# Reordering the entry to the FFN in a fused cross-attention and FFN kernel

## The diff under test

TensorE issues the row transposes of pair 0 before the MLP product of its step, `fc` of r = 1 one step earlier, into the tile of r = 0 (`ps_low[1]`, behind the GELU of r = 0), and `hidden_t` of r = 0 behind it; and `proj` of r = 0 ahead of the row transposes of pair 2. `fc` of r = 2 now waits for VectorE's last read of `ps_low[0]`. Statistics of pair 1 are taken in step 13 and not 14, those of pair 2 in step 15 and not 17; GpSimd normalises pair 1 in step 14 and not 15, and pair 2 in step 16 and not 17. ScalarE copies the transposes of pair 0 earlier in step 15. Of the last MLP item VectorE first does the read of PSUM (L905), then `low_half` of r = 0 and `centre` of r = 1, and only then the item's statistics.

```diff
@@ -275,6 +275,9 @@
         T_FFN = B + ROUNDS * STEPS
 
 
+        def fc_out(r, rt):
+            return ps_low[1 if r == 0 else rt]
+
         def mlp_out(r, b):
             return ps_low[0][:, b % 2] if r == ROUNDS - 1 else ps_low[b % 2][:, 0]
 
@@ -438,7 +441,7 @@
                 if rt == 0:
                     rstd_g(2 * b - 1, 1)
                 else:
-                    if last is None:
+                    if last is None and b > 0:
                         apply_f(b + 2, u)
                     rstd_g(2 * b, 0)
                     pool.wait_ge(xf_ready, 2 * b + 2)
@@ -465,9 +468,9 @@
                 if t == 0 and not last and s < 2:
                     ln_coef(pool, lni, B - 2 + s, s)
                 if last:
-                    if s in (STEPS - 3, STEPS - 1):
-                        k = (s - STEPS + 3) // 2
-                        apply_f(k, k)
+                    if s in (STEPS - 3, STEPS - 2, STEPS):
+                        k = (STEPS - 3, STEPS - 2, STEPS).index(s)
+                        apply_f(k, k % 2)
                     norm_coefs(t, s, last)
                 if it := item(t, s, 3 if last else 4, last):
                     r, half, b = it
@@ -559,7 +562,7 @@
                 act.wait_ge(f1_ready, 2 * r + 2)
                 if not early(r):
                     act.wait_ge(gc_done, r - 1)
-                act.activation(Gf[:, rt], ps_low[1 - rt][:].rearrange("p h n -> p (h n)"), ACT.Gelu,
+                act.activation(Gf[:, rt], fc_out(r, rt)[:].rearrange("p h n -> p (h n)"), ACT.Gelu,
                                accum_out=gsum[:, rt:rt + 1]).then_inc(gelu_done, 1)
 
             def square(r, rt):
@@ -596,7 +599,6 @@
                     for j in range(J2):
                         act.activation(lnb_out[:, j], ps_low[1][:, 1, D:2 * D], ACT.Copy).then_inc(lnb_copied, 1)
                 if s == STEPS - 1:
-                    copy_high(0, 0)
                     gelu(0, 0)
                 if s == STEPS:
                     square(0, 0)
@@ -622,6 +624,8 @@
                 if it := item(t, s, 0, last):
                     r, half, b = it
                     copy_xt(act, ring(r, half, b), b % 2)
+                if last and s == STEPS - 1:
+                    copy_high(0, 0)
                 if s < 2 and t == 0 and not last:
                     ln_apply(act, lni, B - 2 + s, s, Y[:, B - 2 + s], XH[:, B - 2 + s], xq_ready)
                 if s in (3, 4) and t == 0 and not last:
@@ -826,23 +830,26 @@
             def before_tail(s):
                 if s == STEPS - 1:
                     low_parts(0, 0)
+                    stats_f(2, 0)
                 if s == STEPS:
                     centre(0, 0)
+                if s == STEPS + 1:
+                    low_parts(1, 1)
+
+            def behind_drain(s):
+                if s == STEPS + 1:
+                    low_half(0, 0, 0)
+                    low_half(0, 0, 1)
+                    centre(1, 1)
 
             def into_ffn(s):
                 if s in (LEAD, LEAD + 1):
                     shift_x(s - LEAD + 5)
                 if s == LEAD + 4:
                     shift_x(B - 1)
-                if s in (STEPS - 4, STEPS - 2):
-                    k = (s - STEPS + 4) // 2
+                if s in (STEPS - 4, STEPS - 3):
+                    k = s - STEPS + 4
                     stats_f(k, k)
-                if s == STEPS + 1:
-                    low_parts(1, 1)
-                    low_half(0, 0, 0)
-                    low_half(0, 0, 1)
-                    stats_f(2, 0)
-                    centre(1, 1)
 
             def rounds(t, s, last):
                 head = t == 0 and s < LEAD and not last
@@ -906,6 +913,8 @@
                         if fold:
                             ternary_below(part, cut)
                         ln = lnp
+                    if last:
+                        behind_drain(s)
                     dve.wait_ge(low_read, 2 * n + (2 + 2 * RING))
                     bn_rows(dve, ln, b, S[:, b])
                     if fold:
@@ -1030,14 +1039,16 @@
                 if isinstance(r, int) and r == 0:
                     pe.wait_ge(low_read, 2 * (T_FFN - B) + 2 * RING)
                     pe.wait_ge(lnb_copied, 3)
-                elif isinstance(r, int) and r == 1:
-                    pe.wait_ge(low_read, 2 * T_FFN + 2 * RING)
+                elif r == 1:
+                    pe.wait_ge(gelu_done, 1)
                 else:
                     pe.wait_ge(gelu_done, r - 1)
+                    if r == 2:
+                        pe.wait_ge(low_read, 2 * T_FFN + 2 * RING)
                 for h in range(2):
                     parts = [(c, part) for c in range(C2) for part in (XTh, XTl)]
                     for k, (c, part) in enumerate(parts):
-                        last = pe.matmul(ps_low[1 - rt][:, h], part[:, u, c, rt * P:(rt + 1) * P],
+                        last = pe.matmul(fc_out(r, rt)[:, h], part[:, u, c, rt * P:(rt + 1) * P],
                                          WfT[:, c, h * HALF:(h + 1) * HALF], start=(k == 0), stop=(k == 3))
                     last.then_inc(f1_ready, 1)
 
@@ -1066,9 +1077,9 @@
             def ffn(b, u, rt, last=None):
                 r = 2 * b + rt
                 fc(b, u, r, rt)
-                if isinstance(r, int) and r == 2:
+                if r == 2:
+                    proj(0, 0)
                     rows_t(2, 0)
-                    proj(0, 0)
                     hidden_t(1, 1)
                     return
                 hidden_t(r - 1, 1 - rt)
@@ -1093,9 +1104,8 @@
                     fc(0, 0, 0, 0)
                 if s == STEPS:
                     rows_t(1, 1)
-                if s == STEPS + 1:
+                    fc(0, 0, 1, 1)
                     hidden_t(0, 0)
-                    fc(0, 0, 1, 1)
 
             def rounds(t, s, last):
                 if it := item(t, s, 0, last):
@@ -1106,6 +1116,8 @@
                         pe.wait_ge(xm_ready, r * B + (b + 1))
                     pe.wait_ge(t_copied, ring(r, half, b) + 1)
                     blocks_t(pe, ps_t[b % 2], XH[:, b])
+                if last and s == STEPS - 1:
+                    rows_t(0, 0)
                 if it := item(t, s, 1, last):
                     r, half, b = it
                     n = ring(r, half, b)
@@ -1115,8 +1127,6 @@
                         product(pe, side(ps_mid[b % 2]), KT[:, b], XT[:, b % 2]).then_inc(mid_ready, 1)
                     else:
                         product(pe, side(ps_mid[b % 2]), W1g, XT[:, b % 2]).then_inc(mid_ready, 1)
-                if last and s == STEPS - 1:
-                    rows_t(0, 0)
                 for r, half, b in staged(t, s, LOW, last):
                     n = ring(r, half, b)
                     ps = ps_low[b % 2]
```

## The program it belongs to

```python
k, v = ln(x) @ wk + bk, ln(x) @ wv + bv                 # x: the context here
for _ in range(3):
    prev = slots
    q = ln(slots) @ wq + bq
    attn = softmax(k @ q.T * 16) + 1e-8
    attn = attn / attn.sum(axis=1)
    slots = (attn.T @ v) @ wu + bu + prev
    h = ln(slots) @ w1 + b1
    slots = gelu(h) @ w2 + b2 + slots
    slots = ln(slots + cond)
x = x + slots
h = gelu(layernorm(x) @ ternary(W_fc).T)                # 256 -> 1024
x = x + layernorm(h, ln_w, ln_b) @ ternary(W_proj).T    # 1024 -> 256
```

## Where the time went without the edit

| what | value |
|---|---|
| median of 3 runs | 337.73 us |
| the profiled execution, its time and its span | 337.5 us, 335.7 us |
| TensorE busy (share of the span) | 315.6 us (94%) |
| VectorE, ScalarE, GpSimd busy | 278.6, 228.0, 217.2 us |
| TensorE busy, 259 to 263 us from the start | 0.53 of 4.00 us |
| TensorE busy, 273 to 300 us from the start | 27.00 of 27.00 us |
| copy of transposes by ScalarE (L351), mean of one | 592 ns |
| granted TensorE clock over the span | 0.994 |

### Profiler output for the unedited kernel

The page is one execution under the profiler, slowest core; times in us unless marked ns, Lnnn a source line. Parts: engine busy times, 40 slices in busy tenths (PEclk is TensorE's granted clock), DMA queues, the critical chain, the costliest instruction groups (busy, mean ns, idle before and its releaser), DMA issues. The chain is left out here.

```text
span 335.7 us, 6155 instructions
## 1 busy us (share of the span) xinstructions
PE 315.6 (94%) x1758; PEld 259.8 (77%) x1758; DVE 278.6 (83%) x816; ACT 228.0 (68%) x502; POOL 217.2 (65%) x417
## 2 busy tenths in 40 slices
PE   8999999999999989999998999999986799999995
PEld 7888887888888868888877777787862577777774
DVE  4699968899899889999999999977779478888763
ACT  2369985967467867776588764776655497777871
POOL 3269965266689754557987646668766888566331
PEclk9999999999999999999999999999999799999999
DMA  8998000000000000000000000000000000000001
GB/s 284 326 309 365 6 1 0 2 0 1 3 0 0 3 1 0 2 1 1 2 0 0 3 0 2 2 1 0 2 0 0 1 34 33 32 31 2 34 31 62
DMA packets 5312, 13.24 MB, mean 39 GB/s; under 512 B 672, under 2 KB 672, under 8 KB 4896
## 3 DMA queue, kind: packets, MB, share of 16 engines
q1 hardware_dynamic: 4160, 10.88, 8.9%
q10 hardware_dynamic: 1120, 1.98, 1.6%
HBM read 10.76 MB, written 2.10 MB: 38 GB/s over the span
## 5 line engine op out<-in xcount | busy, mean ns | idle before, releaser
L284 DVE BATCH_NORM_STATS2 stats<-S 128x6 f32<-128x256 f32 x112 | 42.1, 417 | 9.7 <-DMA S<-ctx 3.5
L335 PE MATMUL ps_mid<-XT,KT 128*128 128x256 f32 x192 | 46.1, 383 | 3.8 <-ACT XT L351 3.8
L335 PE MATMUL ps_low<-V,PR 128*128 128x257 f32 x192 | 46.4, 384 | 1.1 <-DVE PR L867 0.9
L335 PE MATMUL ps_low<-wn,GT 128*128 128x256 f32 x192 | 45.6, 380 | 1.0 <-ACT GT L655 1.0
L335 PE MATMUL ps_mid<-XT,wt 128*128 128x256 f32 x192 | 45.6, 380 | 0.8 <-ACT XT L351 0.7
L335 PEld LDWEIGHTS ps_low<-V,PR 128*128 128x128 f32 x192 | 35.8, 190 | 8.5 <-DVE PR L867 3.7
L652 ACT ACTIVATE PR<-ps_mid,nmax 128x256 f32<-128x256 f32 x48 | 22.4, 472 | 29.2 <-DVE nmax L877 29.1
L302 POOL TENSOR_TENSOR lnm_ab<-lnm_mv,mhalf 128x2 f32<-128x2 f32 x24 | 17.4, 727 | 37.2 <-DVE lnm_mv L292 37.2
L335 PEld LDWEIGHTS ps_mid<-XT,KT 128*128 128x128 f32 x192 | 34.6, 190 | 8.9 <-ACT XT L351 5.2
L335 PEld LDWEIGHTS ps_low<-wn,GT 128*128 128x128 f32 x192 | 36.1, 190 | 6.6 <-ACT GT L655 1.8
L335 PEld LDWEIGHTS ps_mid<-XT,wt 128*128 128x128 f32 x192 | 34.7, 190 | 5.1 <-ACT XT L351 1.2
(11 more groups left out here) (126 smaller groups left out, 697.7 us busy)
## 6 DMA issues: line engine op xcount, KB each, us to landing
S<-ctx SPq DMA_DIRECT2D x8, 256.0 KB, 3.7
X<-x SPq DMA_DIRECT2D x8, 256.0 KB, 3.5
out<-X SPq DMA_DIRECT2D x8, 256.0 KB, 2.0
rowv<-rows SPq DMA_DIRECT2D x1, 1920.0 KB, 10.0
wf<-w_fc_t SPq DMA_DIRECT2D x1, 1024.0 KB, 11.9
wf<-w_proj_t SPq DMA_DIRECT2D x1, 1024.0 KB, 13.8
wt<-w_tr ACTq DMA_DIRECT2D x1, 512.0 KB, 4.3
wn<-w_nat ACTq DMA_DIRECT2D x1, 512.0 KB, 5.4
```

Source lines behind the costliest of these rows:

```text
L284: dve.bn_stats(ln.st[:, at, j, 0:6], tiles[:, j]).then_inc(ln.stats_done, 1)
L335: last = pe.matmul(dst(m), lhs_t[:, c, m * P:(m + 1) * P], rhs[:, c, 0:n], start=(c == 0), stop=(c == 1))
```

## A guess before measuring

The prediction took TensorE to bound the kernel: 8.3 us to be had less 4.6 us of new idle time, about 3.7 us, put at 4 us for overlap. It forecast 333.7 us, range 331.2 to 336.0.

## Measured

Run time stayed within half a per cent, down by 0.49%.

The changed kernel takes 336.52 us (median of 9, 336.13 to 337.64), the kernel before in the same comparison 338.01 us (median of 9). The ratio is 0.9951, 95% interval 0.9931 to 0.997: faster by 1.0 to 2.3 us, not by the 4 that were forecast.

A forecast was written before the change was run, and what follows sets the result against it.

The forecast's parts named there:

- about 8.3 us to be had: TensorE at the FFN entry: four waits, 6.6 us in all, plus about 1.7 us of low clock; at most 8.3 us.
- the wait of the row transposes of pair 2: TensorE's longest wait at the FFN entry, 4.01 us, held by GpSimd's normalisation behind VectorE's late statistics; should go.
- the waits for the two-part copies: TensorE's waits of 0.98 and 0.96 us at the FFN entry; should go, since these copies start earlier.
- All four old waits: TensorE's waits at the entry to the FFN before the change: 0.98, 0.66, 0.96 and 4.01 us.
- the row transposes of pair 0 would wait 0.7 us: New TensorE wait of about 0.7 us for a 0.59 us copy that the MLP product used to cover.
- the third `fc` 0.9 us: New TensorE wait: the third fc waits about 0.9 us for the last read of its PSUM tile.
- the hidden transposes of r = 2 would wait 1.9 us: New TensorE wait of about 1.9 us: GELU and centring end near 263.8 us, the transposes want to start near 262.
- the projection behind them 1.1 us: New TensorE wait: GpSimd's shift of X holds the next projection by about 1.1 us.
- the new idle time: TensorE's waits that the change adds at the FFN entry, put at 4.6 us in all.
- 0.3 us of gain: Whole kernel: the sum of about 3.7 us was put at 4 us, because some waits may overlap.
- shorter waits would let the clock stay up: Condition on the gain of about 3.7 us: TensorE's clock does not fall, as it had at 0.66 over 5 us.
- The strongest way to the other side: Postponed item stalls GpSimd and ScalarE, the 4 us wait only moves, clock falls, 0.7 us added: 338.4 us; slower 0.04.

## Review

### Why the prediction was wrong

The main cause of the measured outcome: one part of the change splits the last MLP item on VectorE, and takes the item's statistics only after `low_half` of r = 0 (the second of the two-part copies of the hidden rows out of PSUM) and `centre` of r = 1. It made a new wait of 3.84 us on TensorE in place of the old one of 4.01 us, and behind it the clock fell again. With this one part undone and all the rest of the change kept, the kernel took 333.99 us instead of 336.52 (the kernel before took 338.48 us beside the one and 338.01 beside the other).

- *That TensorE bounds the kernel, and that the entry to the FFN held about 8.3 us to be had*: right. The waits of 6.61 us and 1.70 us of low clock are 8.31 us, and the span of the kernel before, the changed one and four variants of it followed this sum within 0.3 us.
- *That the wait of the row transposes of pair 2 would go, and the waits for the two-part copies with it*: right. All four old waits are gone.
- *That the row transposes of pair 0 would wait 0.7 us, and the third `fc` 0.9 us*: right, 0.78 and 0.94 us.
- *That the hidden transposes of r = 2 would wait 1.9 us, for GELU and centring alone, and the projection behind them 1.1 us for GpSimd's shift of X*: this step failed. The centring ended at 263.76 us, as forecast (263.8). But these transposes also wait for their PSUM tile, which VectorE frees by `low_half` of r = 1, in its queue behind `result` of r = 0, and that waits for the shift. So both waits fell on the same instruction and in one piece of 3.84 us, where 1.9 and 1.1 had been set. The shift itself stood on GpSimd behind the last item's coefficients, took 2.24 us, where the median of its eight executions is 1.27 us, and ended at 264.89. With the shift put ahead of the last item the wait was 2.77 us, and with `low_half` moved ahead of `result` 2.11 us: the rest of the 3.84 us was the queue. That 2.11 is near the 1.9 of the forecast is in part luck: it still holds 0.6 us of `low_half`, which the forecast did not have, and TensorE came to the wait at about 262.6 and not at 262. In the sum the new idle time was 5.56 us instead of 4.6 us, and 0.84 of this 1.0 us is this step. The forecast had also added 0.3 us of gain because some waits might overlap; these two did, and the one wait was longer than both together.
- *That shorter waits would let the clock stay up*: this condition failed with the step above, and cost more. With the wait filled by products that nobody reads, and its end where it was, the kernel took 335.04 us: the clock alone is 1.5 us of the 2.5 us that the split cost. The other 1.0 us is the idle time (5.56 us, and 4.55 without the split). The same 16 products took 1.91 us where the granted clock was 1.00 and 3.62 us behind the wait, where it was 0.59 over 5 us. The Trainium skill, page "TensorE: Matmul & The Clock Gate", Part 1, tells of a clock with two levels that follows how busy the engine has been. The traces agree: the clock fell behind this wait and stayed at 1.00 where the wait was filled.
- *The strongest way to the other side*, the old wait moving to the hidden transposes of r = 2 by way of the postponed last item, with the clock falling as before, was named and given 338.4 us. It is the mechanism that happened, and only its size was too high: it kept the three shorter waits, 2.60 us before, beside the new one, and the two short waits in their place came to 1.72 us in all. The chance of 0.04 that the prediction gave to a slower kernel was far too low for this mechanism.

Without the split the kernel came out close to the forecast: idle time of 4.55 us against 4.6, no loss by the clock, and 333.99 us against 333.7. That confirms the size of what was to be had, and not the terms: the waits there are 0.78, 0.94, 1.48 (the first `proj`, for `low_half` of r = 0, which the forecast did not have) and 1.35 us, and it is luck that they add up to the same.

### What to carry to other kernels

An instruction waits for its data and for the place that it writes: follow the buffer's release through the queue of the engine that reads it, and through what that queue's earlier instructions wait for. Before postponing work on one engine, ask which other engine waits for that work, and what stands behind the waiting instruction in that engine's order; here statistics of the last MLP item that came 2.3 us later on VectorE made GpSimd idle for 4.57 us instead of 2.24 us, and TensorE waited 3.84 us in one piece. Two short waits with work between them can cost less than one long wait: here waits of 1.48 and 1.35 us left the clock at 1.00, and one of 3.84 us did not. So a sum of idle times has to say which of them are in one piece.

### What the runs showed of the hardware

The granted clock of TensorE fell after single waits of 4.01, 3.84, 2.77 and 2.11 us, and not after two waits of 1.48 and 1.35 us with about 5 us of work between them, nor where a wait was filled with products that nobody reads. What a fall cost was not the same each time: from 1.59 us (behind the wait of 2.77 us) to 2.72 us (behind that of 3.84 us), and 1.80 us behind the shortest, of 2.11 us.

GpSimd's shift, a sum of two tensors of 128x512, took 2.24 us at this place and 1.27 us as the median of its eight executions in the same kernel. VectorE's centring, which reads two operands from SBUF, ran from 262.48 to 263.76 beside the long one (262.65 to 264.89). The Trainium skill, "GPSIMD Engine Reference", section 1, names such an instruction as one that contends with GpSimd for SBUF. The traces agree. In the kernel with the shift ahead of the last item the same shift ran before the centring of r = 1 had started (256.89 us):

```profile
255.96 1.26 POOL L449 TENSOR_TENSOR X<-X,lnb_out 128x512 f32<-128x512 f32 x1
```

Over the six traces the shift ran 48 times. In the seven cases in which it started while a centring was running it took 2.21 to 2.31 us, and in the other 41 it took 1.26 to 1.28 us. Where a centring started inside a shift with at least 0.3 us of it left, the centring took 1.41 to 2.05 us in place of 1.28, and the shift 1.26 or 1.27: the one that starts second is longer. Read so, about 1 us of the wait of 3.84 us came from the moment at which the shift fell.
